# Making a state-space stage's head and weight preparation inside the dense feed-forward stage ahead of it

**Trace summary.** The page is one execution under the profiler, slowest core; times in us unless marked ns, Lnnn a source line. Parts: engine busy times, 40 slices in busy tenths (PEclk is TensorE's granted clock), DMA queues, the critical chain, the costliest instruction groups (busy, mean ns, idle before and its releaser), DMA issues. The chain is left out here.

```text
span 3170.5 us, 97415 instructions
## 1 busy us (share of the span) xinstructions
PE 2491.7 (79%) x36800; PEld 2083.0 (66%) x36800; DVE 2056.6 (65%) x5137; ACT 1257.5 (40%) x3380; POOL 1165.7 (37%) x1283
## 2 busy tenths in 40 slices
PE   6769993577777778777695999318996899996999
PEld 6767772566656656666684877316775788885776
DVE  4576662777677677664458766447864677775776
ACT  3365552333333333331345555211112677774110
POOL 2215453545445445321220555565202455552000
PEclk9889996798998898987898999758995999997999
DMA  5114442100000000000220444422000000000000
GB/s 157 44 31 141 140 140 74 29 24 20 21 24 21 22 22 24 17 4 4 77 71 6 138 141 140 125 76 68 26 1 29 1 1 0 0 0 27 14 21 20
DMA packets 120872, 154.10 MB, mean 49 GB/s; under 512 B 20362, under 2 KB 102682, under 8 KB 120450
## 3 DMA queue, kind: packets, MB, share of 16 engines
q0 software_dynamic: 26016, 71.08, 8.0%
q1 hardware_dynamic: 94434, 77.07, 7.7%
HBM read 98.01 MB, written 50.07 MB: 47 GB/s over the span
## 5 line engine op out<-in xcount | busy, mean ns | idle before, releaser
L571 POOL DMA_INDIRECT s_ffn_xg<-xn_rows,s_ffn_row_index x286 | 270.7, 946 | 460.7 <-PE s_ffn_xT_ps L762 249.5
L2282 DVE STREAM_TRANSPOSE s_attn_S<-s_attn_o 128x128 f32<-128x128 f32 x256 | 79.2, 309 | 262.1 <-PE s_attn_o L2463 255.5
L2463 PE MATMUL s_attn_o<-s_attn_MQ,s_attn_S 32*32 32x40 f32 x8192 | 151.5, 210 | 99.7 <-issue 62.2
L410 PE MATMUL s_ffn_y_ps<-s_ffn_w_hi,s_ffn_xT_hi 128*128 128x512 f32 x512 | 217.7, 425 | 1.8 <-DVE s_ffn_odd L942 1.8
L196 PE MATMUL s_ffn_xT_ps<-ident,s_ffn_en_xn 128*128 128x128 f32 x256 | 59.8, 321 | 187.7 <-DVE s_ffn_en_xn L165 185.5
L410 PE MATMUL s_ffn_y_ps<-s_ffn_w_lo,s_ffn_xT_hi 128*128 128x512 f32 x512 | 205.3, 401 | 0.0
L410 PE MATMUL s_ffn_y_ps<-s_ffn_w_hi,s_ffn_xT_lo 128*128 128x512 f32 x512 | 205.2, 401 | 0.0
L688 DVE TENSOR_TENSOR s_ffn_exT_lo<-s_ffn_xT_ps,s_ffn_exT_hi 128x256 fp32r<-128x256 f32 x286 | 121.4, 424 | 121.8 <-ACT s_ffn_exT_hi L608 120.8
L2463 PEld LDWEIGHTS s_attn_o<-s_attn_MQ,s_attn_S 32*32 32x32 f32 x8192 | 126.2, 117 | 110.4 <-issue 108.6
L937 DVE SCALAR_TENSOR_TENSOR x<-s_ffn_y_ps,s_ffn_combine,x 128x256 f32<-128x256 f32 x256 | 123.3, 482 | 112.9 <-PE s_ffn_y_ps L410 65.7
L214 ACT COPY s_ffn_en_xT<-s_ffn_xT_ps 128x256 f32<-128x256 f32 x128 | 47.8, 374 | 353.3 <-PE s_ffn_xT_ps L196 353.2
(11 more groups left out here) (390 smaller groups left out, 8247.0 us busy)
## 6 DMA issues: line engine op xcount, KB each, us to landing
ys_rows<-s_ffn_ys SPq DMA_DIRECT2D x286, 128.0 KB, 1.7
xn_rows<-s_ffn_en_xn SPq DMA_DIRECT2D x64, 128.0 KB, 1.7
s_ffn_xg<-xn_rows,s_ffn_row_index POOLq DMA_INDIRECT x286, 2.8
x<-in_L_attn_x_dram SPq DMA_DIRECT2D x4, 1024.0 KB, 10.2
s_ffn_staged<-n_L_ffn_expert_gate_dram SPq DMA_DIRECT2D x16, 256.0 KB, 4.1
s_ffn_staged<-in_L_ffn_expert_up_dram SPq DMA_DIRECT2D x16, 256.0 KB, 4.2
s_ffn_staged<-n_L_ffn_expert_down_dram SPq DMA_DIRECT2D x8, 512.0 KB, 5.8
s_ffn_staged<-in_L_ffn_expert_w_dram SPq DMA_DIRECT2D x16, 256.0 KB, 4.7
```

What stands on the lines that cost most here:

```text
L410: mm = nc.tensor.matmul(out, l, r, start=(start and n == 0), stop=(stop and n == 2))
L571: nc.gpsimd.indirect_dma_start(xg[:, i % XG, :], None, xn_rows, bass.IndirectOffsetOnAxis(ap=row_index[:, i:i + 1], axis=0)).then_inc(xg_l ...
L2282: nc.vector.transpose(S[:], src[:, :, half * STEP + HT:(half + 1) * STEP]).then_inc(S_done, 1)
L2463: mm = nc.tensor.matmul(o_ps[u % 2][h, at:at + STEP], S[h, bg, :], MQ[h, u // 2 % 2, u % 2, bg, half * STEP:(half + 1) * STEP], start=Fals ...
```

**Starting point.**

- median of 3 timed runs: 3163.07 us (3162.6 to 3170.5)
- the profiled execution's own time: 3172.31 us
- its span in the trace: 3170.5 us
- PE busy: 2491.7 us (79%)
- PEld busy: 2083.0 us (66%)
- DVE busy: 2056.6 us (65%)
- ACT busy: 1257.5 us (40%)
- POOL busy: 1165.7 us (37%)
- HBM: read 98.01 MB, written 50.07 MB

**Reference program.**

```python
x = x + 0.5 * L0_ffn(layernorm(x))      # 16 experts, 4 of them per token
x = x + L0_attn(layernorm(x))
x = x + 0.5 * L0_ffn(layernorm(x))
x = x + 0.5 * L1_ffn(layernorm(x))      # dense: 8 experts, weighed by the 2 chosen of 10
x = x + L1_attn(layernorm(x))           # state space
x = x + 0.5 * L1_ffn(layernorm(x))

def L1_ffn(x):
    probs = softmax(x @ gate_w.T + gate_b)
    weights, selected = top_k(probs, 2)          # two of the ten are null experts
    w = weights * (selected < 8);  w = w / (w.sum() or 1)
    combine = one_hot(selected) @ w
    return einsum('te,teh->th', combine, einsum('td,edh->teh', x, expert_w) + expert_b)

def L1_attn(x):
    z, xBC, dt = split(x @ W_in.T, [512, 768, 8])
    xBC = silu(causal_conv4(xBC) + conv_b);  xs, Bc, Cc = split(xBC, [512, 128, 128])
    dtp = softplus(dt + dt_bias);  A = -exp(A_log)
    y = ssd(xs * dtp, dtp * A, Bc, Cc) + D * xs   # scan over the sequence
    t = y * silu(z)
    return (t * rsqrt(mean(t*t) + 1e-5) * norm_w) @ W_out.T
```

**Patch.**

`SsdWeights` holds the state-space weights in memory that outlives the stage. The dense stage ahead loads them, scales the output weights and makes the high parts on ScalarE and the low parts on GpSimd. `Ahead` is a second entry inside that dense stage: as soon as a tile of `x` is final, its statistics, inverse root, normalised values, transposes and the product with the 8 narrow columns for the step sizes are made, `TAKEN` = 15 tiles behind the entry on TensorE, in the bank of the bias products. `ssd` then takes mean, inverse root and product as given. In both dense stages `GT` becomes 4, `BEHIND` 7 and the ring of transposed tiles `RT` 10. The sparse stages share one set of slot indices and one scratch for their results instead of two in turn. Parts of the diff:

```diff
+class SsdWeights:
...
+    def load(self, sp):
+        w = self.a["L1_attn_W_in"].rearrange("(k p) n -> p k n", p=P)
+        for k in range(KC):
+            sp.dma_start(self.w_in[:, k, :], w[:, k, 0:self.DI + self.CONV]).then_inc(self.loaded, 16)
+        sp.dma_start(self.w_out[:], self.a["L1_attn_W_out"].rearrange("(k p) n -> p k n", p=P)).then_inc(self.loaded, 16)
+        sp.dma_start(self.norm_w[:], self.a["L1_attn_norm_w"]).then_inc(self.loaded, 16)
+
+    def scale(self, dve):
+        dve.wait_ge(self.loaded, 64)
+        self.nc.vector.tensor_tensor(self.w_out[:], self.w_out[:], self.norm_w[:].unsqueeze(2).broadcast_to([P, self.XB, D]),
+                                     ALU.mult).then_inc(self.scaled, 1)
+
+    def high(self, act, n):
+        if n == 0:
+            act.wait_ge(self.loaded, 64)
+        if n == 2:
+            act.wait_ge(self.scaled, 1)
+        out, src = ((self.wz_hi[:], self.w_in[:, :, 0:self.DI]), (self.wx_hi[:], self.w_in[:, :, self.DI:]),
+                    (self.wo_hi[:], self.w_out[:]))[n]
+        self.nc.scalar.copy(out, src).then_inc(self.hi_done, 1)
+
+    def low(self, pool, n):
+        pool.wait_ge(self.hi_done, n + 1)
+        out, src, hi = ((self.wz_lo[:], self.w_in[:, :, 0:self.DI], self.wz_hi[:]),
+                        (self.wx_lo[:], self.w_in[:, :, self.DI:], self.wx_hi[:]),
+                        (self.wo_lo[:], self.w_out[:], self.wo_hi[:]))[n]
+        self.nc.gpsimd.tensor_tensor(out, src, hi.bitcast(F32), ALU.subtract).then_inc(self.lo_done, 1)
+
+class Ahead:
+    LAG, GROUP, RX = 6, 4, 4
...
+    def load(self, sp, w):
+        sp.dma_start(self.narrow[:], w).then_inc(self.narrow_loaded, 16)
+
+    def statistics(self, dve, t, x_done):
+
+        nc = self.nc
+        if 0 <= t < self.tiles:
+            dve.wait_ge(x_done, t + 1)
+            nc.vector.bn_stats(self.stats[:, t, :], self.x[:, t, :]).then_inc(self.stats_done, 1)
+        if 1 <= t <= self.tiles:
+            dve.wait_ge(self.stats_done, t)
+            nc.vector.bn_aggr(self.mv[:, t - 1, :], self.stats[:, t - 1, :]).then_inc(self.mv_done, 1)
+
+    def inverse(self, pool, n):
+        nc = self.nc
+        now = slice(n * self.GROUP, (n + 1) * self.GROUP)
+        if n == 0:
+            nc.gpsimd.memset(self.minus_half[:], -0.5).then_inc(self.half_set, 1)
+            pool.wait_ge(self.half_set, 1)
+        pool.wait_ge(self.mv_done, (n + 1) * self.GROUP)
+        nc.gpsimd.tensor_scalar(self.var_eps[:, now], self.mv[:, now, 1], LN_EPS, None, ALU.add).then_inc(self.eps_done, 1)
+        pool.wait_ge(self.eps_done, n + 1)
+        nc.gpsimd.tensor_tensor(self.rstd[:, now], self.var_eps[:, now], self.minus_half[:, now], ALU.pow
+                                ).then_inc(self.rstd_done, 1)
+
+    def normalise(self, dve, t):
+        if not 0 <= t < self.tiles:
+            return
+        dve.wait_ge(self.rstd_done, t // self.GROUP + 1)
+        at_least(dve, self.xT_put, t - self.RX + 1)
+        self.nc.vector.tensor_scalar(self.xn[:, t % self.RX, :], self.x[:, t, :], self.mv[:, t, 0:1], self.rstd[:, t:t + 1],
+                                     ALU.subtract, ALU.mult).then_inc(self.xn_done, 1)
+
+    def on_tensor(self, pe, t):
+
+        nc, g = self.nc, self.g
+        if 0 <= t < self.tiles:
+            pe.wait_ge(self.xn_done, t + 1)
+            at_least(pe, self.copied, t)
+            for k in range(KC):
+                mm = nc.tensor.transpose(self.bank[:, D + k * P:D + (k + 1) * P], self.xn[:, t % self.RX, k * P:(k + 1) * P],
+                                         g.ident[:])
+        if 1 <= t <= self.tiles:
+            if t == 1:
+                pe.wait_ge(self.narrow_loaded, 16)
+            pe.wait_ge(self.copied, t)
+            for k in range(KC):
+                mm = nc.tensor.matmul(self.bank[:, 0:self.width], self.xT[:, (t - 1) % 2, k * P:(k + 1) * P],
+                                      self.narrow[:, k, :], start=(k == 0), stop=(k == KC - 1))
+        if 0 <= t <= self.tiles:
+            mm.then_inc(self.xT_put, 1)
+
+    def on_scalar(self, act, t):
+        nc = self.nc
+        if 0 <= t <= self.tiles:
+            act.wait_ge(self.xT_put, t + 1)
+        if 1 <= t <= self.tiles:
+            nc.scalar.copy(self.product[:, t - 1, :], self.bank[:, 0:self.width]).then_inc(self.got, 1)
+        if 0 <= t < self.tiles:
+            nc.scalar.copy(self.xT[:, t % 2, :], self.bank[:, D:2 * D]).then_inc(self.copied, 1)
@@ -454,8 +579,8 @@
...
@@ -800,7 +925,7 @@
     nc = g.nc
     ET, E, PAIR, TOP = 8, 10, 2, 2
     NU = ET // PAIR
-    GT, BEHIND, RT = 8, 11, 14
+    GT, BEHIND, RT = 4, 7, 10
...
@@ -833,6 +958,12 @@
+        ahead = Ahead(g, st, x, tiles, sem, 8, bias_ps) if g.next == "ssd" else None
+        if ahead:
+            g.ssd_weights.semaphores(sem)
+
+        TAKEN = BEHIND + 8
+        extra = TAKEN + 1 if ahead else BEHIND
         chain = chained(chain_sem)
         block = ctx.enter_context(nc.Block())
@@ -846,6 +977,11 @@
...
+            if ahead:
+                ahead.load(sp, a["L1_attn_W_in"].rearrange("(k p) n -> p k n", p=P)[:, :, 1280:])
+                g.ssd_weights.load(sp)
+                sp.wait_ge(ahead.narrow_loaded, 16)
+                sp.wait_ge(g.ssd_weights.loaded, 64)
             if g.last:
                 for t in range(0, tiles, 4):
                     sp.wait_ge(added, t + 4)
@@ -855,7 +991,21 @@
...
-            entry.on_gpsimd(pool)
+
+
+            first = entry.LAG + BEHIND + 8
+
+            def also(p):
+                n = (p - first) // 4
+                if ahead and p >= first and (p - first) % 4 == 0:
+                    ahead.inverse(pool, n)
+            entry.on_gpsimd(pool, also)
+            if ahead:
+                begun = (tiles + 1 - first) // 4 + 1
+                for n in range(begun, tiles // 4):
+                    ahead.inverse(pool, n)
+                    if n - begun < 3:
+                        g.ssd_weights.low(pool, n - begun)
 
         @block.scalar
@@ -883,8 +1033,12 @@
...
                     nc.scalar.copy(bias_sb[:, u % 2, :], bias_ps[:, 0:D]).then_inc(bias_got, 1)
-
-            entry.on_scalar(act, also, BEHIND)
+                if ahead:
+                    ahead.on_scalar(act, t - TAKEN)
+                    if t in (16, 18, 20):
+                        g.ssd_weights.high(act, (t - 16) // 2)
+
+            entry.on_scalar(act, also, extra)
 
         @block.vector
         def _(dve):
@@ -967,25 +1121,34 @@
...
+                if ahead and t == 12:
+                    g.ssd_weights.scale(dve)
+                if ahead:
+                    ahead.normalise(dve, u - ahead.LAG)
+                    ahead.statistics(dve, u, added)
                 grp = t // GT - 1
                 if t % GT == 1 and 0 <= grp < tiles // GT:
                     centre(grp)
                 if t % GT == 2 and 0 <= grp < tiles // GT:
                     weights(grp)
 
-            entry.on_vector(dve, also, BEHIND + 1)
+            entry.on_vector(dve, also, extra + 1)
 
         @block.tensor
         def _(pe):
             def also(t):
                 u = t - BEHIND
                 if not 0 <= u < tiles:
+                    if ahead:
+                        ahead.on_tensor(pe, t - TAKEN)
                     return
                 if u == 0:
                     pe.wait_ge(w_lo, NU)
                 pe.wait_ge(routed, u // GT + 1)
 
                 at_least(pe, bias_got, u)
+                if ahead and t - TAKEN - 1 >= 0:
+                    pe.wait_ge(ahead.copied, t - TAKEN)
                 nc.tensor.transpose(bias_ps[0:ET, 0:P], combine[:, u, :], g.ident[:]).then_inc(cT_done, 1)
                 cut = lambda v, k: v[:, u % RT, k * P:(k + 1) * P]
@@ -1000,13 +1163,16 @@
                         pe.wait_ge(cT_copied, u + 1)
                         nc.tensor.matmul(bias_ps[:, 0:D], cT[:, u % 2, :], expert_b[:], start=True, stop=True
                                          ).then_inc(bias_done, 1)
+                    if b == 2 and ahead and t - TAKEN >= 0:
+                        pe.wait_ge(bias_got, u + 1)
+                        ahead.on_tensor(pe, t - TAKEN)
 
             def free(t):
                 at_least(pe, xlo_done, t - 1)
 
                 at_least(pe, logit_got, t - 1)
 
-            entry.on_tensor(pe, also, BEHIND, free)
+            entry.on_tensor(pe, also, extra, free)
     return None
 
@@ -1030,13 +1196,13 @@
...
-        wz_hi, wz_lo = (st.sb(f"wz_{p}", [P, KC, DI], F32R) for p in ("hi", "lo"))
-        wx_hi, wx_lo = (st.sb(f"wx_{p}", [P, KC, CONV], F32R) for p in ("hi", "lo"))
-        wo_hi, wo_lo = (st.sb(f"wo_{p}", [P, XB, D], F32R) for p in ("hi", "lo"))
-        w_in = st.sb("w_in", [P, KC, DI + CONV])
+
+        weights = g.ssd_weights if g.has_head else SsdWeights(g, ctx, sem)
+        if not g.has_head:
...
@@ -1134,17 +1304,14 @@
...
-            for k in range(KC):
```

(116 more changed lines are left out.)

**Estimate beforehand.** The prediction took the dense stage ahead as fed tile by tile on TensorE, 7.5 us a tile, with little slack on VectorE. Head -47, TensorE +21, VectorE +10, tail +10, earlier start -20 gave -26 us: 3137 us, range 3117 to 3158.

**Outcome.** The edit saved 1.4% of the run time.

The changed kernel takes 3121.42 us (median of 4 runs, 3117.75 to 3125.47); the kernel before took 3166.74 us beside it (3162.6 to 3170.5). The ratio is 0.986 with a 95% interval of 0.9843 to 0.9877, so it is about 1.4% faster, 45 us.

The account below looks back on a forecast made before the run.

Parts of the forecast that it names:

- The head goes away: State-space stage: about 47 us of the 55.6 us before the step sizes go, with 9 us left for small loads.
- The chain of step sizes behind it stays: State-space stage: the chain of step sizes following the removed head was to remain, with no gain counted for it.
- TensorE pays 21 us for the moved products: Dense stage ahead: two transposes and four narrow products per tile, at some 0.65 us a tile, cost TensorE 21 us.
- The tail, 10 us: End of that dense stage: the last tile's sum passes statistics, inverse root, transpose and product, about 10 us.
- VectorE costs 10 us: Dense stage ahead: statistics and normalisation join a routing chain now running every four tiles, put at 10 us.
- The earlier start: Dense stage ahead: products begin behind the eighth tile and not the twelfth, leaving about 20 us of gain.
- The last dense stage comes out even: Last dense stage: a few us gained by the earlier start, taken back by its additional routing chains.
- The other side: VectorE limits the dense stage, 32 tiles cost 1.5 us more each, last stage loses 10 us: about 3180 us.

**Why the prediction was right in its direction and too small in its gain.**

The forecast was 3137 us with a range of 3117 to 3158 us, and 26 us of gain; measured were 3121.42 us and 45 us.

**Main cause.** The head of the state-space stage stood alone on the path: 55.6 us from the stage's start to the first sum of the step sizes, with no product of the scan running. It is 6.6 us now, and the chain behind it is 4.6 us shorter, so that stage fell from 512.1 to 458.6 us (-53.6 us). The first dense stage took the moved work and still grew by 12.9 us only, from 369.55 to 382.41 us, because its products start 28.9 us earlier; the last dense stage lost 4.4 us. Before rounding this is -45.2 us, which is the measured difference. With the old grouping put back, and head and weights still ahead, the kernel had a ratio of 0.9953 to the kernel before (about 15 us), with the grouping alone 0.9929 (about 22 us), with both 0.986 and, in a second measurement, 0.9842 (45 to 50 us).

**The head goes away: right, its size a little low.** I put 47 us of the 55.6 us on it, with 9 us left for the small loads. 6.6 us were left, so it was 49.0 us.

**"The chain of step sizes behind it stays": wrong.** This is the step of the mechanism that failed. From the first sum to the first normalised tile it took 16.0 us and takes 11.4 us. Two VectorE operations in it, 1.91 and 2.44 us long, ran while GpSimd made the low parts of the weights, and take 0.29 and 0.42 us now. With the weights made in the state-space stage again that stage grew by 10.3 us, 4.0 us of them in this chain; with GpSimd's low parts then put behind the chain, the two operations took 0.29 and 0.42 us once more. The long rows stood in the trace of before; I took their length for the operation's own.

**TensorE pays 21 us for the moved products: the price per tile was about right, the count was not.** I multiplied 0.65 us by 32 tiles. One tile between two products costs 0.58 us where I read it, and only 24 of the tiles have products to stand between: by this estimate 24 x 0.58 = 13.9 us. With the old grouping put back TensorE's busy time in the products grew by 22.6 us over the kernel before; less the 8.2 us that I estimate below for the lower clock of that trace, this is 14.4 us and agrees.

**The tail, 10 us: too small.** The last eight tiles have no product beside them, and the time behind the last product grew by 13.9 us, at a granted clock of 0.65.

**VectorE costs 10 us: too much.** I saw little slack on VectorE; it was busy for 175.5 of the 237.7 us of products (74%) before and for 216.5 of 265.5 us (82%) after. The stretch of products grew by 27.9 us. Of these, 13.9 us are the moved work and some 2.3 us the entries of four tiles that fell behind the start (4 x 0.58, an estimate). TensorE's idle time grew by 5.7 us in all: it waits 6.6 us longer for ScalarE's copies of the routing weights, which stand behind VectorE's routing chain, now one for every four tiles. The clock takes some 4.2 us by the estimate below, and 1.8 us have no place. In a pair of kernels with head and weights ahead and the products 11 tiles behind, groups of four tiles cost TensorE 4.7 us more idle time than groups of eight, while the kernels took 3161.08 and 3160.9 us: a clock of 0.97 against 0.95 evened it out.

**The earlier start, mis-sized.** I took 20 us net of the 31.4 us between the entries of the eighth and the twelfth tile: 4.0 us off for the routing chain, and so some 7.4 us for four tiles' entries behind the start. The first product came 28.9 us earlier. The routing chain cost 2.5 us, as the eighth tile's entry now starts 99.4 us behind the stage's start and not 96.9 us, and the four entries some 2.3 us, so 26.6 us remain. The entries are the part that I priced too high.

**The last dense stage comes out even: wrong.** It lost 4.4 us (270.7 to 266.3 us): the products start 7.5 us earlier, and their stretch grew by 3.1 us.

**The terms together.** I had -47 + 21 + 10 + 10 - 20 = -26 us. In the same order the traces and the estimates above give -49.0 + 13.9 + 7.5 + 13.9 - 26.6 us (7.5 us being 5.7 and 1.8 us), and three terms that I had at nothing: -4.6 us for the chain, -4.4 us for the last dense stage and +4.2 us for the clock. The sum is -45.1 us. The largest errors, 7.1 us on TensorE and 6.6 us on the start, point the same way, so they account for most of the missing gain together with the chain and the last stage.

**The other side** did not come: the moved work cost the first dense stage 12.9 us net and the last one nothing.

**What stays open.** The two halves of the change, each alone, sum up to some 37 us by their ratios, and to 14.3 + 17.8 = 32.1 us by the stages of their traces; together they are 45 to 50 us. Of the 13 us that the traces are apart, 8.9 us lie in the products of the first dense stage and 3.3 us in the state-space stage. In the products TensorE was busy 22.6 us longer with the head alone and 11.5 us with the grouping alone, but only 22.2 us with both. A lower clock would do this. With the time lost estimated as length times one less the granted clock, over stretches of 8 us, it is 12.9 us with the head alone and 14.0 us with the grouping alone, against 8.9 us with both and 4.7 us before, which makes 13.3 us. Whether the single changes bring these falls by their schedule or had them by chance isn't settled: the same program lost 8.9 us by this estimate in one trace and 6.0 us in a second, and was 3 us shorter there, but the ratios of several executions show a gap too.

**What to carry to other kernels.**

A stage's head, its weights' preparation and its small products can be made inside the stage ahead of it, if that stage has one saturated engine and the moved pieces are short: here 49 us alone on the path became some 14 us between products and 14 us of tail. Count the tiles that really have something to hide behind, and the tail of the others. An operation that is several times longer than its like elsewhere in the trace (1.91 us against 0.29 us for 128x256) may be a wait in disguise: look what the neighbouring engine did until the moment it ended. And when two halves of a change are measured apart, read the granted clock beside their times before adding them up.

**What the runs showed of the hardware.**

VectorE waits for GpSimd inside an operation. In the kernel before and in that with the weights made late, an operation from on-chip memory to on-chip memory that started while GpSimd subtracted two tensors ended 0.15 to 0.3 us behind GpSimd's, 1.6 to 2.4 us long where 0.3 to 0.4 us is its own length. The profile counts it as busy. With the low parts put behind the chain, it was two normalisations (0.74 us together elsewhere) that took 2.53 and 3.50 us, though the row of the first starts 0.05 us ahead of GpSimd's subtraction. An operation that reads its product from the accumulation banks and has one input in on-chip memory did not wait (changed kernel, in the middle of a GpSimd operation of the same kind):

```profile
2325.92 3.49 POOL L261 TENSOR_TENSOR ssd_wx_lo<-ssd_w_in,ssd_wx_hi 128x1536 fp32r<-128x1536 f32 x1
...
2326.84 0.48 DVE L1096 SCALAR_TENSOR_TENSOR s_ffn_odd<-s_ffn_y_ps,s_ffn_combine,s_ffn_odd 128x256 f32<-128x256 f32 x1
```

In the 3.49 us of this subtraction VectorE ran only operations of that form, all 0.47 to 0.49 us long, so this low part held up nothing; the dense stage took 382.4 us with the weights made in it and 382.3 us without. The Trainium skill, SBUF — State Buffer, "Who interferes with whom", has this rule: the second of VectorE's port pairs is shared with GpSimd and held for a whole instruction, taken by VectorE in a two-port mode or with two inputs in SBUF (on-chip memory), and not with one input outside those modes. The traces agree, with 1.91 and 2.44 us against 0.29 and 0.42 us on one side and 0.48 us on the other.

TensorE's clock falls in the middle of a stage that is nearly full. In the first trace of the changed kernel it was 0.83 in a stretch of 8 us in which TensorE was busy throughout, right behind one in which it was busy for 6.2 of 8 us, and 0.62 in another (2.4 GHz is 1.00 and 1.2 GHz is 0.50). The second trace of the same program had only one of the two. At the place of the other, both traces show TensorE waiting 1.3 us and then 0.3 us in the same rows; the products behind were 0.23 us apart in one and 0.43 us apart in the other.
